# Two expert layers: GpSimd asks for the rows of tile n+3 ahead of giving away the answers of tile n-1

**Trace summary.** One profiled execution on the slowest core, in us unless ns is written; L12 is line 12 of the kernel. 1 busy time (PEld: TensorE's weight loads), 2 busy tenths in 40 slices (PEclk: granted clock), 3 DMA queues, 4 the chain that ended last, 5 costly groups with the idle time before them and its releaser, 6 DMA issues. The chain is left out here.

```text
span 2561.2 us, 52598 instructions
## 1 busy us (share of the span) xinstructions
PE 2327.5 (91%) x18199; PEld 2047.2 (80%) x18199; DVE 1322.8 (52%) x3939; ACT 870.8 (34%) x2148; POOL 517.4 (20%) x616
## 2 busy tenths in 40 slices
PE   9968999997994899997999879999787999999997
PEld 9957999996873789996888667777557888888986
DVE  3663333335997211113888635655577264472744
ACT  2411222224881233332333213433344343342430
POOL 1223322322432444431222110000021010010100
PEclk9979999998995899999999867999889999999999
DMA  3124455611102686662000000000002633527265
GB/s 117 29 64 134 143 163 156 181 53 45 51 25 63 198 239 207 205 177 59 20 19 1 10 4 6 7 7 9 12 15 63 178 95 103 167 56 201 73 160 157
DMA packets 234545, 235.02 MB, mean 92 GB/s; under 512 B 29736, under 2 KB 214942, under 8 KB 234270
## 3 DMA queue, kind: packets, MB, share of 16 engines
q1 hardware_dynamic: 220638, 203.56, 28.5%
q0 software_dynamic: 11520, 27.54, 3.4%
q10 hardware_dynamic: 2240, 1.99, 0.3%
HBM read 277.77 MB, written 35.45 MB: 122 GB/s over the span
## 5 line engine op out<-in xcount | busy, mean ns | idle before, releaser
L572 PE MATMUL f_pg<-f_vxT,f_w 128*128 128x128 f32 x2112 | 260.7, 278 | 3.1 <-DVE f_vxT L642 3.1
L572 PEld LDWEIGHTS f_pg<-f_vxT,f_w 128*128 128x128 f32 x2112 | 256.1, 195 | 4.6 <-DVE f_vxT L642 4.6
L584 PE MATMUL f_po<-f_wd,f_hid 128*128 128x192 f32 x1440 | 254.3, 326 | 1.2 <-DVE f_vout L668 0.7
L584 PEld LDWEIGHTS f_po<-f_wd,f_hid 128*128 128x128 f32 x1440 | 231.2, 190 | 2.0 <-issue 1.7
L545 POOL DMA_INDIRECT f_answers<-f_vout,f_to_row x120 | 118.5, 987 | 422.8 <-DVE f_vout L666 250.6
L653 DVE TENSOR_TENSOR f_hid<-f_silu,f_pg 128x128 f32<-128x128 f32 x336 | 81.8, 284 | 207.1 <-ACT f_silu L621 191.8
L621 ACT ACTIVATE f_silu<-f_pg 128x128 f32<-128x128 f32 x336 | 78.5, 277 | 292.5 <-PE f_pg L578 272.7
L626 ACT ACTIVATE f_hid<-f_pg,f_b 128x128 f32<-128x128 f32 x384 | 106.3, 375 | 196.0 <-PE f_pg L578 196.0
L578 PE MATMUL f_pg<-f_vxT,f_wr 64*128 64x128 f32 x2112 | 151.1, 285 | 0.0
L2565 POOL TENSOR_TENSOR s_small<-s_small,s_half 128x2 f32<-128x2 f32 x64 | 44.4, 693 | 504.6 <-DVE s_small L2892 504.6
L578 PEld LDWEIGHTS f_pg<-f_vxT,f_wr 64*128 64x128 f32 x2112 | 128.0, 188 | 14.7 <-issue 0.4
(11 more groups left out here) (412 smaller groups left out, 4854.0 us busy)
## 6 DMA issues: line engine op xcount, KB each, us to landing
f_wd<-in_L_ffn_W SPq DMA_DIRECT2D x64, 576.0 KB
f_wd<-in_L_ffn_WdT SPq DMA_DIRECT2D x56, 576.0 KB
f_w<-in_L_ffn_W SPq DMA_DIRECT2D x64, 384.0 KB
f_w<-in_L_ffn_WgT SPq DMA_DIRECT2D x56, 384.0 KB
f_w<-in_L_ffn_WuT SPq DMA_DIRECT2D x56, 384.0 KB
s_w<-in_w SPq DMA_DIRECT2D x64, 288.0 KB, 3.7
f_wr<-in_L_ffn_W SPq DMA_DIRECT2D x128, 96.0 KB
s_w<-in_w SPq DMA_DIRECT2D x64, 192.0 KB, 4.2
```

What stands on the lines that cost most here:

```text
L572: pe.matmul(pg[j][:, a * ROWS:(a + 1) * ROWS], lift[a][r][:, j * 128:j * 128 + 128], xT[r][:, 0, :], start=(a == 0), stop=False, skip_grou ...
L584: last = pe.matmul(po[:, 0:D], hid[r][:, j, :], wd[r][:, j, :], start=(at == 0), stop=(at == FC - 1))
```

**Starting point.**

| | us |
|---|---|
| median of 3 runs | 2569.57 |
| the runs | 2563.82, 2569.94, 2569.57 |
| profiled execution, its own time | 2563.13 |
| its span from the first to the last instruction | 2561.2 |
| first experts stage (8 experts, 56 tiles), PE's lifting of the first to that of the last tile | 209.3 to 571.4 |
| second experts stage (16 experts, 64 tiles), PE's lifting of tile 2 to that of tile 63 | 859.05 to 1150.88 |

**Reference program.**

```python
# layer 0: 8 experts, gated
out = jnp.zeros_like(xf)
for e in range(E):
    w_e = jnp.sum(top_w * (top_idx == e), axis=-1)
    h = jax.nn.silu(xf @ Wg[e].T) * (xf @ Wu[e].T)
    out = out + h @ Wd[e].T * w_e[:, None]
# layer 1: 16 experts, with biases
def step(y, params):
    W1e, b1e, W2e, b2e, ge = params
    h = jax.nn.gelu(jnp.einsum('bld,df->blf', x, W1e) + b1e, approximate=False)
    out = jnp.einsum('blf,fd->bld', h, W2e) + b2e
    return (y + ge[..., None] * out, None)
```

**Change tried.** GpSimd's list runs one index further, and gives the answers of tile n-1 where it gave those of tile n. The list becomes fetch 0, 1, 2, 3, 4, give 0, fetch 5, give 1, and so on; the last entry is give NT-1. No instruction is added or removed, and the waits inside `fetch` and `give` are as before.

```diff
             for n in range(3):
                 fetch(n)
-            for n in range(NT):
+            for n in range(NT + 1):
                 if n + 3 < NT:
                     fetch(n + 3)
-                give(n)
+                if n:
+                    give(n - 1)
             for r in range(3):
                 pool.wait_ge(sent[r], 16 * len(range(r, NT, 3)))
```

**After the run.** New time over old: 0.995, so faster.

The changed kernel takes 2556.6 us (median of 10 runs, 2551.39 to 2563.84), the kernel before 2569.65 us (10 runs, 2563.82 to 2577.02). The ratio is 0.995, with a 95% interval of 0.9932 to 0.9968: 13 us less, and 8.2 to 17.5 us by the interval. The forecast was 2556 us.

What follows compares the result with a forecast made beforehand. PE bounds the kernel (busy 91%), losing 13.8 us to late gathered rows in the second experts stage. Of 15.7 us excess, 1.8 stays: 2569.6 - 13.9 = 2556 us, range 2547 to 2564.

Steps and rivals of the forecast that it cites:

- The mechanism: Second experts stage: rows wanted 4.63 us after issue, slow gathers landing later; asking one step, 4.53 us, earlier removes the waits.
- The 2.7, 3.7 and 6.4 us: Shortest, median and longest time from a gather's issue to landing, read as over all gathers.
- What was costed at nothing: GpSimd's moved wait for the turning of tile n+2, and the starts and ends of the stages: no cost.
- 15.7 - 1.8 = 13.9 us: Second experts stage: 15.7 us of waits for rows removed, 1.8 us kept in long runs of weight loads.
- the pure pace: Second experts stage with PE never waiting: 4.526 us a step, 276.1 us for 61 steps.
- the 1.8 us: What three long runs of loads keep: 0.11 us x 17 steps, from a 4.63 us step at 304 GB/s.
- the first run: First of three stretches without skipped loads, second stage: 863.58 to 884.78, 4 steps, 266 GB/s at share 0.95.
- The excess of 15.7 over 13.8 us: Second stage: time above the unwaited pace exceeds PE's idle time because PE's records after a wait are longer.
- Rival 1: Long load runs capped at 281 to 283 GB/s; PE waits at line 572, only 6.6 us return: 2563 us; chance 0.18.
- Rival 2: Gathers queue behind everything and land a step later, at 9.2 us; nothing won: 2570 us; chance 0.07.
- Rival 3: Slower: weight loads miss their lifting at line 572, second stage, about 40 tiles; 2590 us at 8 us loads; chance 0.05.
- the prediction's own signs of being wrong: Idle at line 572 or 584 after weight DMAs, long GpSimd waits before line 539, or time moving in untouched stages.

Runs made afterwards that it cites:

- experiment 2: New order in the first experts stage (8 experts) alone, old order in the second, against the kernel before: ratio 1.0006 (0.9996 to 1.0017).
- experiment 3: New order in the second experts stage (16 experts) alone, against the kernel before: median 2554.5 us, ratio 0.9944 (0.9931 to 0.9957).
- experiment 7: Opposite move on the kernel before: each tile's rows asked for one step later, behind giving answers away; 2971.66 us, 402 us more.
- experiment 4: Kernel before, old order, second experts stage loading weights for its first three tiles only; PE busy for all 276.12 us of the stage.
- experiment 1: The changed kernel run once more without edit: 2555.55 us (4 runs), ratio 0.9947 to the kernel before; second stage 278.76 us.
- Experiment 8: Changed kernel plus 40 identity matmuls behind PE's last step in both experts stages: 2555.34 us (6 runs), ratio 0.9952 to the kernel before.
- experiment 6: New order, every tile of the second experts stage loading its weights: 61 steps in 280.32 us, 304 GB/s.
- experiment 5: Old order, every tile of the second experts stage loading its weights: 282 GB/s, all PE waits before the transposes.

**Why the prediction came out right.**

**The bound and the place.** The gain was put into one line of one stage, and it is there: line 564's 13.8 us of idle time are 0.0, the first stage is unchanged (experiment 2), and the second stage alone gives it all (experiment 3).

**The mechanism.** Lead against landing, both ways: one step more takes all waits for rows away, one step less costs 3.9 us in each step (experiment 7). That the lateness comes from the loads beside the gathers was taken from their spread and is shown by experiment 4. That the waits put down to ACT's line 626 were waits for gathers too was argued there, and the trace of before bears it out: at each of the 23 waits before line 564 in the stage, the seven put down to line 626 among them, the last recorded step of the semaphore that this tile's gather counts up comes 0.04 us ahead of PE's start.

One reading was wrong, by luck without harm. The 2.7, 3.7 and 6.4 us of the earlier trace rows are not of both stages but of the 56 gathers of the first: asked for 200 to 600 us alone, the view gives the same three figures, and for the second stage it gives none. There the trace lacks some of these semaphore steps; the last one recorded for each gather comes 2.7 to 6.2 us after its issue, with a median of 4.2. After the change it comes after 2.7 to 6.5 us, with a median of 4.4: the gathers land no sooner, they are only asked for some 9 us ahead.

**What was costed at nothing.** GpSimd's new wait, the gather of tile n+5 behind the turning of tile n+2, shows in the whole trace of after four times, 12.3 us together, and these are the gathers of tiles 3 and 4 at the starts of the two stages, where GpSimd would have waited for its first scatter anyway (12.10 us before the change in the second stage, 6.58 us now). In the steady state it never waits.

**The sum.** 15.7 - 1.8 = 13.9 us were forecast; 14.3 us came in the stage, which stays 1.4 us above the pure pace where 1.8 were expected. The total came to 13 us, and the 13.9 lie within its interval. That the stage agrees to 0.4 us is partly luck: by the old order it took 291.83 and 293.86 us, and in the profiles of the new one it stays 1.4, 2.6 (experiment 1), 2.0 (3) and 1.2 us (8) above the pure pace.

The size of the 1.8 us was right, their reason was not. The term was 0.11 us for each of 17 steps, from a limit of 304 GB/s. In the profile after, the two longer runs of loads go at 306 and 308 GB/s without a wait, and the 1.4 us lie in the first run (18.92 us against 18.1 at the pure pace) and in single steps. In experiment 1 one late load makes up 1.6 us; in experiment 3 the longest run (1072.30 to 1109.96) took 37.66 us against 36.2, at 294 GB/s. It is single loads that come late, in other places in other executions, and not a rate that cannot be passed. I had read a share of 0.93 to 0.95 as work that leaves only the rest of 1.0; the share reaches 1.05 where traffic is dense, so 1.0 is no ceiling of that figure. I had also left out the first run, which by the same reading points to 266/0.95 = 280 GB/s.

Two smaller readings do not hold either. The excess of 15.7 over 13.8 us does not come from longer records: the transposes take 0.44 us with a wait (867.57) and without one (872.10). PE's busy time is 278.01 us there and 276.12 in experiment 4; the difference is 0.08 us for each of 23 waits, about the overlap with the record ahead that a wait takes away. And GpSimd works outside the two stages too, for 517.4 us in all against 222 us in them; only this list belongs to them.

**The rivals.** Rival 1, the weights in the rows' place, was too strong in its price: it comes in, as 0.4 us in the stage and as 1.6 us in another execution, but experiment 6 asks for all loads and still loses only 4.2 us to the pure pace. Its limit, a rate of 281 to 283 GB/s as the most, was a rate that PE's waits had set. The Trainium skill says that DMAs of all issuing engines run on the same 16 DMA engines and interleave ("DMA: Bandwidth & Descriptors", section "Issuing engines are not separate DMA queues"). Experiment 4 agrees: without SP's loads GpSimd's gathers landed after 3.8 us at most. It was no argument against the change, which needed no bandwidth, only an earlier place. The Trainium skill's 341 GB/s for one transfer of 1 MB ("DMA: Bandwidth & Descriptors", section "Bandwidth") was reached in no stretch of two or more tiles of the second stage; over eight tiles the highest rate is 316 GB/s (experiment 6, 1018.72 to 1054.94). Rival 2 fell with the first turning on time. Rival 3 needed loads of over 7.5 us in all of about 40 tiles; tile 5's load was late at 7.19 us by 0.27 us, and one more by 0.18. So the margin on that side was as thin as the lead of 6.76 to 7.09 us had told, but it held.

**What was not foreseen.** Two of the prediction's own signs of being wrong came up: a wait of the lifting for a load, in the first long run and of 0.27 us only, and time that moves in stages which the change does not touch. I took the stages behind as unchanged. They do the same work, and in a single execution they can give back the whole gain, as the profiled one did. Over the runs they do not: the medians keep 13 of the 14.3 us. The range, 2547 to 2564, held the median and all ten runs, though it was built on the scatter of three.

**What to carry to other kernels.**

When one engine's list holds both requests for later inputs and hand-overs of finished outputs, put each request at the earliest place at which its own condition holds: a hand-over that waits for the current work delays every request behind it. Whether it pays is a comparison of two numbers of the trace, the lead of the request and the time to landing in that stage's traffic, and nothing is gained in a stage where the lead already suffices. A DMA share or rate next to an engine that waits tells what that engine asked for, and is not yet a limit; load the traffic on purpose to find the limit.

**What the runs showed of the hardware.**

In the second stage a gather of 128 rows landed 2.7 to 3.8 us after its issue (median 2.8) without loads beside it (experiment 4), and with the loads of the kernel before 2.7 to 6.2 us (median 4.2), as far as the steps of its semaphore are recorded. In a mixture of loads, gathers and scatters the DMA engines moved 304 GB/s over 280 us and 316 GB/s over 36 us (both experiment 6).

Not expected was how much PE's clock makes executions of one and the same kernel differ. Ten runs of the changed kernel fall into six of 2551.4 to 2556.6 us with a mean granted clock of 0.939 to 0.941, and four of 2561.6 to 2563.8 us with 0.936 to 0.938. From lifting tile 63 to the end, the same work took 1402.2 us in experiment 5 and 1425.2 us in the first profile of after, with PE busy for 1278.96 and 1299.78 us. The old order has such executions as well: three of its ten runs were near 2577 us where the others were 2563.8 to 2569.9.

What decides it for one execution stays open, and so does a part that the new order may have in it. In the five profiles in which the second stage asks for its rows as before or later (before, experiments 2, 4, 5 and 7) the rest took 1402.2 to 1414.8 us, with a clock of 0.89 to 0.92 in its first 63 us. In the five with the new order there (after, experiments 1, 3, 6 and 8) it took 1416.7 to 1425.2 us, with a clock of 0.78 three times, 0.92 once and 0.95 with the fill. The two groups do not overlap. Where a kernel with the new order ran several times, its profiled execution was the slowest or the second slowest, and by the medians the rest can have grown by little: 13 of 14.3 us are kept, with an interval from 8.2 to 17.5. Experiment 8 took away the low clock in one place, but its fill cost 3.5 to 4.0 us, so it does not tell what the low clock costs. For a change of 13 us, single executions are no measure: two profiled ones said 0.
